# Grouping the fp32r and the bf16 matmuls of a split-precision product: a two-layer adaptive FFN on eight cores

## The chip, the cores and the metric

The kernel runs on eight cores of one Trainium2 chip, each core on its own eighth of the batch (8 of 64 batch elements, 512 rows). Nothing is exchanged between cores. The time is that of the slowest core, in device microseconds.

## The reference, cut to what matters

```python
# layer 0: a mixture of 8 kernels per batch element, chosen by a small MLP of cond_128
att   = softmax(mlp(cond_128))                       # per batch element, 8 weights
y     = einsum('boi,bih->boh', einsum('bk,koi->boi', att, weight), x) + att @ bias_k
# 64 experts of rank 16, the best 16 of them per row, gated
G     = gates(top_k(y @ Wr.T, 16))                   # softmax of the 16 best scores
h     = einsum('nd,krd->nkr', y, A)                  # 64*16 = 1024 columns
x     = x + 2.0 * einsum('nkr,kdr->nd', h * G[:, :, None], B)
# layer 1: a grouped convolution of 9 taps, a dense product with an int8-valued matrix
z     = conv(x, weight) + ctx
x     = x + z @ (qw * sw).T + bias
```

## The kernel before, in words

All large products are in float32 accuracy by splitting: each operand is cut into a high part kept as fp32r and a low rest, and a product is the sum of three: high x high and low x high, both in fp32r, and high x low, in bf16. In each triple all three matmuls have a stationary operand of 128x128 and stream 512 columns into one PSUM bank. A core's rows are four quarters t = 0..3 of 128 rows (T = 4).

The stages that the change touches:

- The product with A is formed in two halves of 512 columns. The first half, `step(c)` (L875), goes chunk by chunk (c = 0..7, of 128 inputs each) and for each chunk does the four x_hi matmuls, then the four x_lo, then the four bf16 ones. The second half is `rest_of(t, chunks)` (L892): for each quarter t it runs over the chunks and for each chunk over the three parts (`hidden_part`, L869: part 0 x_hi, part 1 x_lo, both against a_hi; part 2 the bf16 copy of x_hi against a_lo). For t = 0 it is called in two pieces of four chunks with small score matmuls between (L1047 to L1057), for t = 1, 2, 3 in one piece of eight (24 matmuls).
- `mixed(t)` (L910) multiplies the result with the mixed kernel matrix, in matmuls of 256 and 128 columns. `mixed(1)` (L1072) comes behind the last `rest_of` and waits for p_lo of all quarters: ScalarE first copies the finished bank to p_hi (L439), then VectorE forms p_lo (L610).
- `project(t)` (L922) multiplies the gated result with B. Each quarter has two halves h of 512 output columns, and each half eight chunks c with two fp32r matmuls (`lead`: L928 hg_hi, L929 hg_lo, against b_hi) and one bf16 matmul (`rest`: L933, hg_bf against b_lo). In the first quarter all leads of both halves come first and the sixteen rests at the end, since B's low part is still being made; in quarters 1 to 3 the three matmuls of a chunk follow one another. VectorE drains a half (L658, L662) and frees its bank for the next quarter (`x1_sb`); hg_lo is VectorE's (L641), hg_bf GpSimd's (L386).
- Behind them come `convolve(t)` (L959) and `quantized(t)` (L986), the latter in fp32r matmuls alone.

TensorE runs its list in the order in which the code writes it; a wait holds back all that stands behind it. The order is written out by hand from L1047 to L1092. Loads and stores are issued by SyncE in a written order of their own, each waiting for the buffer it overwrites.

Of the kernel before, what the change touches and what calls it, by code (L numbers as in the profile page):

```python
# [21 lines left out]
def adaln_ffn_core(nc, x, xa, mlp, rowvec, mixk, wr, a1, an, b, q, conv_taps, sw, bias, out):  # L22
# [12 lines left out]
    LC = L // P  # L35
    KX = wr.shape[1] // LC
    JC = an.shape[0]
# [3 lines left out]
    KH = JC // 2  # L41
# [19 lines left out]
    with ExitStack() as ctx:  # L61
# [140 lines left out]
        P1 = (6, 7, 0, 1)  # L202
# [6 lines left out]
        def sem(name):  # L209
            return ctx.enter_context(nc.semaphore(name))  # L210
# [24 lines left out]
        hg_hi_sb, hg_lo_sb, hg_bf_sb = sem("hg_hi_sb"), sem("hg_lo_sb"), sem("hg_bf_sb")  # L235
# [32 lines left out]
        def a_lo_of(c):  # L268
            return a_lo[:, c, :]
# [593 lines left out]
        def _(pe):  # L863
# [5 lines left out]
            def hidden_part(bank, c, t, part, first, final):  # L869

                w, v = (x_hi, x_lo, x_bf)[part], a_lo_of(c) if part == 2 else a_hi[:, c, :]
                return pe.matmul(ps[:, bank, :], w[:, c, t * P:(t + 1) * P], v,  # L872
                                 start=(first and part == 0), stop=(final and part == 2))
# [18 lines left out]
            def rest_of(t, chunks):  # L892

                for c in chunks:
                    if t == 0:
                        pe.wait_ge(a1_lo_sb, c + 1)
                    for part in range(3):
                        last = hidden_part(P1[t], c, t, part, c == 0, c == LC - 1)
                if chunks[-1] == LC - 1:
                    last.then_inc(p_ps, 1)  # L900

# [20 lines left out]
            def project(t):  # L922

                ts = slice(t * P, (t + 1) * P)

                def lead(h, c):
                    hs = slice(h * HALF, (h + 1) * HALF)
                    pe.matmul(ps[:, X1[h], :], hg_hi[:, c, ts], b_hi[:, c, hs], start=(c == 0), stop=False)  # L928
                    pe.matmul(ps[:, X1[h], :], hg_lo[:, c, ts], b_hi[:, c, hs], start=False, stop=False)  # L929

                def rest(h, c):
                    hs = slice(h * HALF, (h + 1) * HALF)
                    return pe.matmul(ps[:, X1[h], :], hg_bf[:, c, ts], b_lo[:, c, hs], start=False, stop=(c == JC - 1))  # L933

                for h in range(2):
                    if t >= 1:
                        pe.wait_ge(x1_sb, 2 * (t - 1) + h + 1)
                    for c in range(JC):
                        if h == 0 and c % KH == 0:
                            pe.wait_ge(hg_lo_sb, 2 * t + c // KH + 1)  # L940
                        if h == 0 and t == 0:
                            pe.wait_ge(b_hi_sb, c + 1)
                        lead(h, c)
                        if t >= 1:
                            if h == 0 and c % KH == 0:
                                pe.wait_ge(hg_bf_sb, 2 * t + c // KH + 1)
                            last = rest(h, c)
                    if t >= 1:
                        last.then_inc(x1_ps, 1)
                if t == 0:  # L950
                    pe.wait_ge(hg_bf_sb, 2)
                    for h in range(2):
                        for c in range(JC):
                            if h == 0:
                                pe.wait_ge(b_lo_sb, c + 1)
                            last = rest(h, c)
                        last.then_inc(x1_ps, 1)
# [54 lines left out]
            for t in range(T):  # L1012
                at = LOGITS + t * NK
                pe.wait_ge(h_own_sb, t + 1)
                last = pe.matmul(ps[:, SMALL, at:at + NK], h_own[:, t, :], mlp_sb[:, W2:W2 + NK], start=False, stop=(t == T - 1))  # L1015
# [28 lines left out]
            for t in range(T):  # L1044
                last = pe.matmul(ps[:, SMALL, S_PRE + t * KX:S_PRE + (t + 1) * KX], sc_t[:, t * P:(t + 1) * P], stack2[:, :], start=True, stop=True)  # L1045
            last.then_inc(s_pre_ps, 1)
            rest_of(0, range(0, LC // 2))  # L1047
            pe.wait_ge(agg_b_sb, 1)
            pe.wait_ge(rsw_sb, 1)
            pe.wait_ge(s_pre_sb, 1)  # L1050
            pe.wait_ge(agg_w_sb, T)
            for t in range(T):
                at = SC + t * KX
                pe.matmul(ps[:, SMALL, at:at + KX], agg_w[:, t, :], s_pre[:, t, :], start=True, stop=False)  # L1054
                last = pe.matmul(ps[:, SMALL, at:at + KX], agg_b[:, t, :], rsw[:, :], start=False, stop=True)
            last.then_inc(sc_ps, 1)
            rest_of(0, range(LC // 2, LC))  # L1057
            rest_of(1, range(LC))
            pe.wait_ge(agg_lo_sb, T)
            pe.wait_ge(agg_bf_sb, T)  # L1060
# [5 lines left out]
            for t in range(T):  # L1066
                last = pe.transpose(ps[:, G_T, t * P:(t + 1) * P], gates[:, t, :, :].rearrange("p u k -> p (u k)"), ident[:, :])
# [3 lines left out]
            pe.wait_ge(p_lo_sb, 2 * T)  # L1071
            mixed(1)  # L1072
            project(0)
            pe.wait_ge(h_sum, 4)
            mixed(2)
            project(1)
            pe.wait_ge(h_sum, 6)
            mixed(3)
            project(2)
            pe.wait_ge(taps_lo_sb, 1)  # L1080
            pe.wait_ge(taps_bf_sb, 1)
# [88 lines left out]
```

## Time and profile before

| | us |
|---|---|
| median of 3 runs (165.04 to 183.66) | 165.24 |
| profiled execution, its own time | 165.32 |
| its span, first to last instruction of the slowest core (core 2) | 163.5 |
| TensorE busy in the span | 155.8 |
| VectorE / ScalarE / GpSimd busy | 120.4 / 69.9 / 20.9 |
| spans of the eight cores | 160.9 to 163.5 |

The span is 1.8 us shorter than the execution's time; this much lies around it, before the first and after the last instruction. Busy times are sums over one core. Matmul durations in the trace are latencies: consecutive matmuls overlap in the pipeline, so what one of them costs is read from start to start, or from end to end, and not from its duration.

### The profile page before, as it was taken

The numbers are of one execution on the slowest core, as the hardware profiler recorded it, in microseconds if no ns is written. First come the engines' busy times: TensorE is split into PE (matmuls) and PEld (weight loads), VectorE is DVE, ScalarE is ACT, GpSimd is POOL, SyncE is SP. The second block draws the span as 40 slices with busy tenths as digits, with TensorE's granted clock in tenths as the row PEclk, the third lists the DMA queues.
The fourth block names the chain that finished last, engine by engine and source line by source line (L and its number), as shares of the span: only waits on it lengthen the run. The fifth ranks groups of instructions, "written<-read, shape, count | busy, mean of one in ns | idle before, by whom it ended". The sixth has DMA issues, their size and how long they took to land.

```text
span 163.5 us, 2108 instructions; the slowest of 8 cores (160.9 to 163.5 us)
## 1 busy us (share of the span) xinstructions
PE 155.8 (95%) x771; PEld 107.5 (66%) x779; DVE 120.4 (74%) x219; ACT 69.9 (43%) x121; POOL 20.9 (13%) x20
## 2 busy tenths in 40 slices
PE   6899999999999998799999999999999999999990
PEld 2377656776756564677565575585578898888880
DVE  1370999995997966999692799778839878887111
ACT  3884997699778453208835305002200502202000
POOL 2000030000000000425050554031005000000000
PEclk9999999999999999879999999999999999999999
DMA  6899999999478999394588370261144063120311
GB/s 146 225 311 343 288 359 338 335 330 345 145 232 247 297 325 258 112 347 162 151 217 265 81 181 8 55 163 38 35 93 131 2 137 122 45 87 0 128 64 64
DMA packets 16332, 29.48 MB, mean 180 GB/s; under 512 B 1218, under 2 KB 9538, under 8 KB 16322
## 3 DMA queue, kind: packets, MB, share of 16 engines
q1 hardware_dynamic: 16322, 29.35, 59.7%
q8 instruction: 6, 0.10, 0.3%
q14 instruction: 4, 0.03, 0.1%
HBM read 25.15 MB, written 4.20 MB: 179 GB/s over the span
## 4 chain that ended last, share of the span: by engine, by line
PE 94%; ACT 2%; DVE 1%; issue 1%; ACTq 0%
PE ps L872 28%; PE ps L995 18%; PE ps L928 10%; PE ps L929 9%; PE ps L933 8%; PE ps L968 5%; PE ps L916 3%; PE ps L973 2%; PE ps L905 2%; PE ps L918 1%; PE ps L867 1%; ACT L483 1%; PE ps L1045 1%; PE ps L1054 1%; PE ps L1015 1%
## 5 line engine op out<-in xcount | busy, mean ns | idle before, releaser
L928 PE MATMUL ps<-b_hi,hg_hi 128*128 128x512 f32 x64 | 34.7, 542 | 0.0
L872 PE MATMUL ps<-a_hi,x_hi 128*128 128x512 f32 x64 | 28.6, 509 | 0.3 <-ACT a_hi L418 0.3
L929 PE MATMUL ps<-b_hi,hg_lo 128*128 128x512 f32 x64 | 25.9, 404 | 0.0
L995 PE MATMUL ps<-q_hi,z_lo 128*128 128x512 f32 x64 | 25.2, 394 | 0.0
L995 PE MATMUL ps<-q_hi,z_hi 128*128 128x512 f32 x64 | 25.0, 391 | 0.0
L481 ACT ACTIVATE z_hi<-z 128x512 fp32r<-128x512 f32 x8 | 4.6, 624 | 39.9 <-DVE z L686 39.9
L872 PE MATMUL ps<-a_hi,x_lo 128*128 128x512 f32 x64 | 21.4, 395 | 0.0
L933 PE MATMUL ps<-b_lo,hg_bf 128*128 128x512 bf16 x60 | 21.0, 387 | 0.1
L872 PE MATMUL ps<-a_lo,hg_bf 128*128 128x512 bf16 x60 | 19.5, 386 | 0.1
L386 POOL CAST hg_bf<-hg_hi 128x512 bf16<-128x512 f32 x8 | 9.1, 1168 | 57.7 <-DMA bias_bc<-bias 45.4
L933 PEld LDWEIGHTS ps<-b_lo,hg_bf 128*128 128x128 bf16 x64 | 6.1, 96 | 14.9 <-issue 13.2
L872 PEld LDWEIGHTS ps<-a_hi,x_hi 128*128 128x128 f32 x64 | 12.7, 203 | 2.7 <-ACT a_hi L418 1.2
L929 PEld LDWEIGHTS ps<-b_hi,hg_lo 128*128 128x128 f32 x64 | 12.7, 198 | 1.9
L872 PEld LDWEIGHTS ps<-a_lo,hg_bf 128*128 128x128 bf16 x64 | 5.6, 97 | 12.7 <-issue 10.3
L872 PEld LDWEIGHTS ps<-a_hi,x_lo 128*128 128x128 f32 x64 | 12.4, 194 | 2.2
L995 PEld LDWEIGHTS ps<-q_hi,z_lo 128*128 128x128 f32 x64 | 12.0, 188 | 2.7
L928 PEld LDWEIGHTS ps<-b_hi,hg_hi 128*128 128x128 f32 x64 | 13.2, 207 | 0.8
L995 PEld LDWEIGHTS ps<-q_hi,z_hi 128*128 128x128 f32 x64 | 12.0, 188 | 2.5
L658 DVE SCALAR_TENSOR_TENSOR x_ph<-ps,xb 128x512 f32<-128x512 f32 x8 | 8.5, 1068 | 6.5 <-PE ps L933 6.5
L390 POOL TENSOR_TENSOR xb<-xb,bias_bc 128x1024 f32<-128x1024 f32 x4 | 9.6, 2396 | 26.5 <-DVE xb L662 26.5
L968 PE MATMUL ps<-taps,runs_hi 128*128 128x256 f32 x64 | 12.5, 306 | 0.0
L700 DVE SCALAR_TENSOR_TENSOR xb<-ps,sw_bc,xb 128x512 f32<-128x512 f32 x8 | 6.0, 749 | 7.8 <-PE ps L995 7.8
(131 smaller groups left out, 264.7 us busy)
## 6 DMA issues: line engine op xcount, KB each, us to landing
raw<-q SPq DMA_DIRECT2D x8, 512.0 KB, 8.3
slot<-xa SPq DMA_DIRECT2D x7, 512.0 KB, 9.7
slot<-an SPq DMA_DIRECT2D x4, 512.0 KB, 16.1
slot<-b SPq DMA_DIRECT2D x4, 512.0 KB, 16.1
raw<-an SPq DMA_DIRECT2D x4, 512.0 KB, 11.8
raw<-b SPq DMA_DIRECT2D x4, 512.0 KB, 5.3
xb<-x SPq DMA_DIRECT2D x4, 512.0 KB, 9.9
x_phases<-x_ph SPq DMA_DIRECT2D x4, 512.0 KB, 4.5
```

Of the source, the lines that this page charges most:

```text
L386: pool.tensor_copy(hg_bf[:, cs, ts], hg_hi[:, cs, ts].bitcast(f32)).then_inc(hg_bf_sb, 1)
L390: pool.tensor_tensor(xb[:, t, :], xb[:, t, :], bias_bc[:, :], ALU.add).then_inc(x1_bias, 1)
L481: act.activation(z_hi[t % 2][:, hs, :], z[:, hs, :], ACT.Copy).then_inc(z_hi_sb, 1)
L658: dve.scalar_tensor_tensor(out=x1_ph[:, :, h * HALF // PH:(h + 1) * HALF // PH].rearrange("p h m -> p m h"), in0=ps[:, X1[h], :].rearrange ...
L700: dve.scalar_tensor_tensor(out=xs, in0=ps[:, Y[h], :], scalar=sw_bc[:, 0:1], in1=xs, op0=ALU.mult, op1=ALU.add).then_inc(y_sb, 1)
L872: return pe.matmul(ps[:, bank, :], w[:, c, t * P:(t + 1) * P], v, start=(first and part == 0), stop=(final and part == 2))
L916: pe.matmul(ps[:, bank, at:at + 2 * P], p_hi[:, t, ks], agg_hl[:, t, :, :].rearrange("p u n -> p (u n)"), start=True, stop=False)
L928: pe.matmul(ps[:, X1[h], :], hg_hi[:, c, ts], b_hi[:, c, hs], start=(c == 0), stop=False)
L929: pe.matmul(ps[:, X1[h], :], hg_lo[:, c, ts], b_hi[:, c, hs], start=False, stop=False)
L933: return pe.matmul(ps[:, X1[h], :], hg_bf[:, c, ts], b_lo[:, c, hs], start=False, stop=(c == JC - 1))
L968: return pe.matmul(ps[:, Z[bt] + g // 2, at:at + 2 * P], runs_hi[:, bt * NG + g, s:s + M], taps[:, s, g, :, :].rearrange("p u n -> p (u n) ...
L995: last = pe.matmul(ps[:, Y[h], :], w[:, c, :], q_hi[:, c, hs], start=(c == 0 and part == 0), stop=(c == LC - 1 and part == 1))
```

## The change

In `rest_of` the loop over the chunks does only parts 0 and 1 (fp32r), and a second loop over the same chunks does part 2 (bf16). In `project` of the quarters 1 to 3 all sixteen leads of a half come first and its eight rests behind them; the wait for GpSimd's bf16 copy, which stood at the first rest of either group of four chunks, stands once ahead of the first rest and asks for both. The number and form of the matmuls stay.

```diff
@@ rest_of
                 for c in chunks:
                     if t == 0:
                         pe.wait_ge(a1_lo_sb, c + 1)
-                    for part in range(3):
-                        last = hidden_part(P1[t], c, t, part, c == 0, c == LC - 1)
+                    for part in range(2):
+                        hidden_part(P1[t], c, t, part, c == 0, False)
+                for c in chunks:
+                    last = hidden_part(P1[t], c, t, 2, False, c == LC - 1)
                 if chunks[-1] == LC - 1:
                     last.then_inc(p_ps, 1)
@@ project
                         lead(h, c)
-                        if t >= 1:
-                            if h == 0 and c % KH == 0:
-                                pe.wait_ge(hg_bf_sb, 2 * t + c // KH + 1)
+                    if t >= 1:
+                        if h == 0:
+                            pe.wait_ge(hg_bf_sb, 2 * t + 2)
+                        for c in range(JC):
                             last = rest(h, c)
-                    if t >= 1:
                         last.then_inc(x1_ps, 1)
```

(The last line shown, the increment of x1_ps, stands behind the loop over the rests, once a half, as before.)

## Rows read from the trace of the kernel before

**Rows 1.** The page: granted TensorE clock in forty slices; the chain that ended last.

```profile
PEclk9999999999999999879999999999999999999999
...
PE 94%; ACT 2%; DVE 1%; issue 1%; ACTq 0%
```

**Rows 2.** Timeline, core 2, end of rest_of(3): start us, us, engine, line, [idle before].

```profile
64.95 0.60 ACT L439 ACTIVATE p_hi<-ps 128x512 fp32r<-128x512 f32 x1 [2.80 <-PE ps L872]
...
65.58 0.69 DVE L610 TENSOR_TENSOR p_lo<-ps,p_hi 128x512 bf16<-128x512 f32 x1 [1.56 <-ACT p_hi L439]
...
66.42 0.36 PE L916 MATMUL ps<-agg_hl,p_hi 128*128 128x256 f32 x1 [1.50 <-DVE p_lo L610]
```

**Rows 3.** Cores (span, mean granted clock); busy times and clock of a stretch, core 2.

```profile
core 0: 160.9 us, clock 1.000
core 1: 163.3 us, clock 0.990
core 2: 163.5 us, clock 0.990
core 3: 163.4 us, clock 0.990
core 4: 163.0 us, clock 0.997
...
core 7: 161.5 us, clock 1.000
...
68.54:71.64 3.10, 3.10 (x9) 2.47 (x9) 3.10 (x8) 0.00 (x0) 2.02 (x2) 0.51 0.70 253
```

(After the stretch and its length: busy us and count of PE, PEld, DVE, ACT, POOL, then the granted clock, the DMA share and GB/s.)

**Rows 4.** The chain, core 2 (start, length): rest_of(3), quantized(0) and quantized(1).

```profile
59.37 5.56 PE ps L872 x24
...
124.26 7.47 PE ps L995 x32
...
134.79 7.26 PE ps L995 x32
```

**Rows 5.** Timeline, core 2, project(1): second chunk, and the sixteenth (fourteen triples on).

```profile
83.26 0.58 PE L928 MATMUL ps<-b_hi,hg_hi 128*128 128x512 f32 x1
...
92.96 0.58 PE L928 MATMUL ps<-b_hi,hg_hi 128*128 128x512 f32 x1
```

**Rows 6.** Timeline, core 2, project(0): first and last of nineteen leads, then the rests.

```profile
73.03 0.39 PE L929 MATMUL ps<-b_hi,hg_lo 128*128 128x512 f32 x1
...
77.11 0.39 PE L929 MATMUL ps<-b_hi,hg_lo 128*128 128x512 f32 x1
77.56 3.40 PE L933 MATMUL ps<-b_lo,hg_bf 128*128 128x512 bf16 x15
```

**Rows 7.** Timeline, core 2, steps 4 and 5: bf16, then eight fp32r, then bf16.

```profile
23.82 1.04 PE L872 MATMUL ps<-a_lo,hg_bf 128*128 128x512 bf16 x4
...
25.63 1.09 PE L872 MATMUL ps<-a_hi,x_lo 128*128 128x512 f32 x4
26.56 1.04 PE L872 MATMUL ps<-a_lo,hg_bf 128*128 128x512 bf16 x4
```

**Rows 8.** Timeline, core 2: what the reordered matmuls and their successors wait for.

```profile
40.74 0.68 DVE L584 TENSOR_TENSOR a_lo<-slot,a_hi 128x512 bf16<-128x512 f32 x1
...
41.08 0.41 PE L1054 MATMUL ps<-s_pre,agg_w 128*128 128x64 f32 x2
...
91.09 2.15 POOL L386 CAST hg_bf<-hg_hi 128x512 bf16<-128x512 f32 x2 [6.03 <-ACT hg_hi L464]
...
93.60 0.68 DVE L662 SCALAR_TENSOR_TENSOR xb<-ps,xb 128x512 f32<-128x512 f32 x1
...
95.72 0.48 PE L928 MATMUL ps<-b_hi,hg_hi 128*128 128x512 f32 x1
```

**Rows 9.** Core 0: project(2)'s first matmul (timeline); TensorE's longest wait (waits).

```profile
93.57 0.48 PE L928 MATMUL ps<-b_hi,hg_hi 128*128 128x512 f32 x1
...
PE ps L916 <- DVE p_lo L610: 1.5, 1, 1.5
```

## The prediction, made before the changed kernel was run

> **What bounds the kernel now.** I read the page first. TensorE is 94% of the chain that ended last [rows 1], so the kernel is a list of matmuls, and what counts is the spacing from one to the next. Next I looked for the places where TensorE waits. Behind the start there is one: at the end of rest_of(3) it stands idle for 1.50 us while ScalarE makes p_hi and VectorE p_lo [rows 2]. Both had been idle before that, for 2.80 and 1.56 us, so they are waiting for TensorE: when rest_of ends sooner, this pair starts sooner, and the stall moves without growing. Third, the clock: the page's row of granted clock dips in one place only, and core 2 has 0.51 of full speed (the lower level, 1.2 GHz) from 68.54 to 71.64 us, right behind that idle [rows 3]. Cores 1 and 3 have the same mean clock of 0.990; core 0 has 1.000 and ends 2.6 us earlier. The slowest cores are the ones with the stretch.
>
> Then the spacing itself. In the interleaved order, the eight triples of rest_of(3) take 5.56 us, 0.695 us each [rows 4], and fourteen of project(1) take 92.96 - 83.26 = 9.70 us, 0.693 each [rows 5]: 231 ns a matmul. The kernel already has the grouped order elsewhere. In project(0), eighteen steps from lead to lead take 77.11 - 73.03 = 4.08 us, 227 ns each; the fifteen recorded rests take 3.40 us, with the last one's 0.38 us of latency off 3.02 us for fourteen steps, 216 ns each [rows 6]. So a bf16 matmul behind a bf16 matmul is 15 ns cheaper than the average of the mixture, and an fp32r matmul in a settled run about 4 ns.
>
> **The change part by part.** No matmul goes and none is added. No DMA is issued or moved, and nothing on the lists of SyncE, GpSimd, VectorE or ScalarE changes. 80 triples change their order: 4 x 8 in rest_of and 3 x 2 x 8 in project. Now they cost 80 x 0.693 = 55.44 us. They become eleven groups (five in rest_of, as its first quarter is in two pieces, and six halves in project).
>
> The 80 bf16 matmuls: 216 ns each in a run. The first one behind fp32r is dearer: the four rests of step 5 end at 26.56 + 1.04 = 27.60, the fp32r ones ahead of them at 25.63 + 1.09 = 26.72, so four take 0.88 us, and with three at 216 the first took 232 [rows 7]. That gives 80 x 0.216 + 11 x 0.016 = 17.46 us. This term is firm, as both its prices come from the same operation and shape.
>
> The 160 fp32r matmuls: no row shows sixteen of this form directly behind eight bf16 ones, so this price is bounded. Below: the settled run of project(0), 227 ns [rows 6]. Above: quantized(0), a run of 32 fp32r matmuls of the same shape that never settles, 7.47 / 32 = 233 ns, while quantized(1) with its 7.26 / 32 = 227 is at the low end [rows 4]. The nearest row is step 5, eight fp32r behind a bf16 group: they end 26.72 - (23.82 + 1.04) = 1.86 us behind it, 232.5 ns each [rows 7]. I take the first eight of a run near that and the rest near 227, so 229.5 on average: 160 x 0.2295 = 36.72 us. The ends are 160 x 0.2267 = 36.27 and 160 x 0.2334 = 37.34.
>
> The sum: 17.46 + 36.72 = 54.18 us against 55.44, a gain of 1.26 us, with 0.64 and 1.71 at the ends. About 0.77 of it lies in project (0.13 a half), the rest in rest_of.
>
> By rule, the Trainium skill ("TensorE: Matmul & The Clock Gate", Back-to-back issue gap) gives a spacing that knows only the column count and the clock, 512 / 2.4 + 2.5 = 215.8 ns as an estimate. The bf16 run agrees with it [rows 6]; the fp32r runs at the full clock do not (227 and more), nor does the mixture at 231. Read strictly it would make the order worth nothing, and the gain 0; if grouped fp32r came down to it too, the gain would be 55.44 - 240 x 0.2158 = 3.6 us. The measured rows decide against both.
>
> Does the gain get through? Each wait behind a reordered matmul has to be covered.
>
> - In rest_of(0) the waits for a1_lo come a little sooner in the list, after two matmuls a chunk instead of three. The last of these rests, chunk 7, ends at 40.74 + 0.68 = 41.42 [rows 8], and its matmul comes behind the score matmuls that begin at 41.08 and take over 1 us, and after six more. No cost. The score matmuls themselves wait for s_pre, which stands ahead of that rest on VectorE's list and so is done about when it starts, 0.3 us before them; this piece's gain is 0.04 us. Without that cover this piece's gain would be lost, no more.
> - In project the wait for hg_bf now asks for both casts at once, but sixteen matmuls in. For project(2) GpSimd ends them at 91.09 + 2.15 = 93.24, and the quarter begins at 95.72 [rows 8], so the wait is hidden by 2.5 us plus sixteen matmuls. Behind it stand the eight rests, and VectorE's drain behind those. Without cover it would cost what is missing of the second cast, 1.1 us at most.
> - The second group of hg_lo is needed after eight matmuls, not twelve, and each quarter needs the bank that VectorE drains. On VectorE's list hg_lo(2) stands ahead of that drain, and the drain ends at 93.60 + 0.68 = 94.28, 1.44 us before project(2) begins [rows 8]. The gain up to there is some 0.7 us. If VectorE moved with TensorE not at all, 0.7 us of cover would remain. Core 0 bears it out: it begins project(2) 2.15 us earlier (93.57) and has no wait longer than the 1.5 us ahead of mixed(1) [rows 9].
>
> So I take the whole 1.26 us as gained on every core. The profiled execution is 165.32 us (163.5 of span, 1.8 around it), 0.1 us off the median of 165.24, and the sum gives 164.0 us on either.
>
> **The rivals.**
>
> *The fp32r runs never settle* (0.14): sixteen at 233 ns as in quantized(0). For it: step 5 shows 232.5 behind bf16. Against it: project(0) settles. The gain is 0.64 us, the time 164.7.
>
> *The spacing does not follow the order, or the gain turns into a wait* (0.06): 165.3. For it: the 1.50 us idle shows that TensorE does wait for VectorE, and VectorE is busy until shortly before. Against it: the 216 ns of two grouped stretches and core 0's freedom from waits. The Trainium skill's rule above, which has no order in it, would give this time.
>
> *The low clock goes away on all cores* (0.05): then the slowest core is one like core 7, 161.5 of span, and not core 2, 163.5 [rows 3]: 2.0 us less, 162.0 us. Against it: the idle and the short matmuls of mixed(1) stay as they are, and at least three cores fall there. A core like core 4, which ends at 163.0 with a mean clock of 0.997 [rows 3], would eat up most of it.
>
> *A second low stretch on a core that already has one* (0.06), the case on the other side: the idle comes some 0.5 us sooner, and the low clock begins earlier or is granted twice. Price: from 68.54 to 71.64 the nine matmuls that touch the stretch take 3.10 us [rows 3], eight at 227 ns would take 1.8, and some 0.2 us of mixed(1) run slow ahead of it: about 1.5 us. 164.0 + 1.5 = 165.5 us, slower than before by 0.2. It decides as soon as such a stretch costs more than the 1.26 gained. Against it: no core of the trace has two, and behind mixed(1) TensorE never stops.
>
> **How the numbers follow.** The likeliest case (0.69) is 164.0 us; its own range, from the fp32r bounds with 0.3 us for which core comes last, is 163.3 to 164.7. The range for 8 in 10 adds the unsettled run with the same 0.3 us above, and 0.2 us below, by which the cores with the stretch differ: 163.1 to 165.0. It leaves out the vanished low clock below, and the lost gain and the second low stretch above, 0.17 together. 2% is 3.3 us, about what a measurement of this kernel can tell from no change. Faster by more needs 161.9 or less: the low clock gone and a gain above its middle, or grouped fp32r matmuls that run below every row read here, 0.06 in all. Slower by more needs 168.5: only two extra low stretches on one core would cost that, 0.02. Within 2%: 0.92.
>
> **What would show it.** Right: project(1), from its first matmul to the first of mixed(3), takes about 0.26 us less; L933 stands in runs with 216 ns from start to start; the 0.58 us latency of L928 [rows 5] remains only behind the rests, once a half; in the chain the pieces of rest_of with 24 matmuls lose about 0.13 us each; the 1.50 us idle ahead of L916 stays at 1.5; some cores still have their low clock behind it. Wrong: leads spaced at 233 ns or more through a whole run; a new idle before L928 released by VectorE or GpSimd; an idle ahead of mixed(1) that has grown by the gain; a low clock at another place or on no core at all.

## The result, and the profile after

Four runs of the changed kernel have a median of 163.8 us, four of the kernel before beside them 165.3; the ratio is 0.9903, with an interval of 0.9883 to 0.9922. One execution of each kernel, at 183 us, is left out of the ratio: in that of the changed kernel cores 4 and 5 have a mean granted clock of 0.835, and every execution of third_fp32r below has such cores. By the ratio the gain is 1.6 us and by the 2% bound no change; the forecast was 164.0 us, within 163.1 to 165.0. The profiled execution took 163.74 us, 1.58 less than before, and its span is 162.0. The page, part by part (span, granted clock in forty slices, chain):

```profile
span 162.0 us, 2116 instructions; the slowest of 8 cores (159.1 to 162.0 us)
...
PEclk9999999999999999999999999999999999999999
...
PE 92%; DMA 4%; ACT 1%; DVE 1%; issue 0%; SPq 0%
```

The dip of the clock in [rows 1] is gone from this page, but only because another core now comes last. The cores, with span and mean granted clock:

```profile
core 0: 161.9 us, clock 0.989
...
core 5: 159.1 us, clock 1.000
core 6: 162.0 us, clock 1.000
core 7: 161.2 us, clock 0.989
```

In [rows 3] the slowest cores had the low stretch behind mixed(1). Here cores 0, 1 and 7 have it, and core 6, which has not, still ends last.

The matmuls' spacing first, in the timeline of core 6 (lines are two higher than before: L918 opens a mixed quarter, L930 and L931 are the leads, L935 the rests):

```profile
67.83 0.35 PE L918 MATMUL ps<-agg_hl,p_hi 128*128 128x256 f32 x1 [1.50 <-DVE p_lo L610]
...
80.41 0.47 PE L918 MATMUL ps<-agg_hl,p_hi 128*128 128x256 f32 x1
...
86.00 0.39 PE L931 MATMUL ps<-b_hi,hg_lo 128*128 128x512 f32 x1
86.22 1.90 PE L935 MATMUL ps<-b_lo,hg_bf 128*128 128x512 bf16 x8
87.78 0.58 PE L930 MATMUL ps<-b_hi,hg_hi 128*128 128x512 f32 x1
88.19 0.39 PE L931 MATMUL ps<-b_hi,hg_lo 128*128 128x512 f32 x1
...
89.58 0.39 PE L931 MATMUL ps<-b_hi,hg_lo 128*128 128x512 f32 x1
...
91.39 0.39 PE L931 MATMUL ps<-b_hi,hg_lo 128*128 128x512 f32 x1
91.62 1.90 PE L935 MATMUL ps<-b_lo,hg_bf 128*128 128x512 bf16 x8
93.17 0.47 PE L918 MATMUL ps<-agg_hl,p_hi 128*128 128x256 f32 x1
```

Read from end to end. The leads end at 86.39 and the eight rests at 88.12: 1.73 us, 216 ns each, the first of them included. The next eight leads end at 89.97 (1.85 us, 231 ns each) and the last eight at 91.78 (1.81 us, 226 ns each): 228.8 ns over the sixteen. The long first lead, 0.58 us, stands behind the rests only. From mixed(2) to mixed(3) it takes 93.17 - 80.41 = 12.76 us, where before it took 13.05 (L916 at 80.61 and at 93.66). The idle of 1.50 us ahead of mixed(1) is the one of [rows 2], unchanged.

The chain of the same core (start, length) answers to [rows 4]:

```profile
60.92 5.42 PE ps L872 x24
...
123.17 7.47 PE ps L997 x32
...
133.70 7.26 PE ps L997 x32
```

Every reordered stage is shorter by the same amount on all eight cores, to about 0.02 us and with one exception, measured between the ends of matmuls: rest_of's four quarters from 22.36 to 21.85 us in all, project(1) and project(2) 13.05 to 12.76 each, and from the convolution's first matmul to the last matmul of all (project(3) lies in it) 52.66 to 52.35. That is 0.51 + 0.89 = 1.40 us a core. The exception is core 3, whose project(2) takes 12.81 us: its first lead stands right behind the end of VectorE's drain (91.71 + 0.67 = 92.38; timeline). It costs 0.05 us on a core that ends at 159.7, and it is the only new wait of TensorE seen in these stages.

```profile
91.71 0.67 DVE L662 SCALAR_TENSOR_TENSOR xb<-ps,xb 128x512 f32<-128x512 f32 x1
...
92.43 0.50 PE L930 MATMUL ps<-b_hi,hg_hi 128*128 128x512 f32 x1
```

Why, then, is core 6 last? Its start, in its timeline (the six fillers are the warm-up ahead of the first step):

```profile
4.95 2.72 PE L867 MATMUL ps<-filler 128*128 128x512 bf16 x6
8.29 2.08 PE L872 MATMUL ps<-a_hi,x_hi 128*128 128x512 f32 x4 [0.62 <-ACT a_hi L418]
10.16 1.91 PE L872 MATMUL ps<-a_hi,x_lo 128*128 128x512 f32 x4
11.87 1.92 PE L872 MATMUL ps<-a_lo,hg_bf 128*128 128x512 bf16 x4
```

It stands idle for 0.62 us behind the warm-up, until ScalarE has the first a_hi, and then runs four fp32r matmuls in 11.87 - 10.16 = 1.71 us, 427 ns each: the spacing of the lower clock. Core 5 waits 0.34 us there, its second four (the ones with x_lo) take 0.92, and it begins mixed(1) 2.87 us before core 6 (its timeline):

```profile
64.96 0.35 PE L918 MATMUL ps<-agg_hl,p_hi 128*128 128x256 f32 x1 [1.50 <-DVE p_lo L610]
```

The other six cores begin mixed(1) between 65.00 and 66.26 us. So the late start costs 1.6 to 2.9 us, as much as the low stretch or more (on core 0, from the start of mixed(1) to that of mixed(2), 14.20 us in place of 12.58: 1.6 us). Core 4 of the kernel before had the same late start (0.80 us idle, first four matmuls 2.08 us); it was the one core of [rows 3] with a mean clock of 0.997 and a span of 163.0.

The books of the two profiled executions: VectorE's last instruction begins at 158.78 us on core 6, at 159.87 on core 2 before, 1.09 us earlier. Project gives 0.89 of that, and the low stretch that core 6 lacks 1.61 (its mixed(1) to mixed(2) takes 12.58 us from start to start, core 2's took 14.19); but core 6 reaches mixed(1) 1.41 us later (67.83 against 66.42), though rest_of gave it 0.51. Another 0.4 us of the span lies behind that instruction, in the last write.

### The profile page after: what moved, and what is told of

The parts are those of the page before. It is cut to its first block, busy times and chain, and to the rows that moved or that the text cites. A ratio compares the mean times of both kernels' runs of the same rounds, so it can differ in the third digit from the quotient of the medians.

```text
span 162.0 us, 2116 instructions; the slowest of 8 cores (159.1 to 162.0 us)
## 1 busy us (share of the span) xinstructions
PE 154.7 (96%) x779; PEld 112.0 (69%) x779; DVE 120.7 (75%) x219; ACT 70.1 (43%) x121; POOL 20.6 (13%) x20
## 4 chain that ended last, share of the span: by engine, by line
PE 92%; DMA 4%; ACT 1%; DVE 1%; issue 0%; SPq 0%
PE ps L872 29%; PE ps L997 18%; PE ps L930 9%; PE ps L931 9%; PE ps L935 9%; PE ps L970 5%; DMA slot<-xa 4%; PE ps L918 3%; PE ps L975 2%; PE ps L907 2%; PE ps L920 1%; PE ps L1047 1%; PE ps L1056 1%; PE ps L1017 1%; PE ps L1057 1%; DVE xb L700 0%
## 5 line engine op out<-in xcount | busy, mean ns | idle before, releaser
L930 PE MATMUL ps<-b_hi,hg_hi 128*128 128x512 f32 x64 | 25.8, 403 | 0.0
L931 PE MATMUL ps<-b_hi,hg_lo 128*128 128x512 f32 x64 | 25.0, 390 | 0.0
L872 PE MATMUL ps<-a_hi,x_hi 128*128 128x512 f32 x64 | 23.7, 433 | 0.6 <-ACT a_hi L418 0.6
L872 PE MATMUL ps<-a_hi,x_lo 128*128 128x512 f32 x64 | 22.0, 406 | 0.0
L872 PE MATMUL ps<-a_lo,hg_bf 128*128 128x512 bf16 x64 | 17.0, 397 | 0.0
L935 PE MATMUL ps<-b_lo,hg_bf 128*128 128x512 bf16 x64 | 15.0, 380 | 0.0
L930 PEld LDWEIGHTS ps<-b_hi,hg_hi 128*128 128x128 f32 x64 | 12.1, 188 | 2.7
L931 PEld LDWEIGHTS ps<-b_hi,hg_lo 128*128 128x128 f32 x64 | 12.0, 188 | 2.4
L464 ACT ACTIVATE hg_hi<-stage 128x512 fp32r<-128x512 f32 x8 | 4.8, 628 | 16.0 <-DVE stage L634 16.0
```

The costliest lines, as they stand in the source:

```text
L464: act.activation(hg_hi[:, half * KH:(half + 1) * KH, t * P:(t + 1) * P], stage[:, half, :, :], ACT.Copy).then_inc(hg_hi_sb, 1)
```

## The experiments

**Either half alone.** rest_only keeps the diff's first part, project_only its second.

> Only rest_of is grouped; project stays interleaved. If the order sets the spacing and nothing waits in exchange (theory), rest_of(3) takes 5.42 us as in the changed kernel (5.56 before), and mixed(2) to mixed(3), which holds project(1), stays at 13.05 us; the gain on every core is 0.50 us of the 1.39. If the gain of the changed kernel came as one piece, for instance because VectorE or the drains got ahead (rival), the part in rest_of would show up as a longer idle ahead of mixed(1) than 1.50 us.

> Only project(1) to project(3) are grouped; rest_of stays interleaved. Theory: rest_of(3) stays at 5.56 us, the stretches mixed(2) to mixed(3) and mixed(3) to convolve(0) fall from 13.05 to 12.76 us each, the gain on every core is 0.89 us. Rival (the early part of the gain is what lets project run freely): less than 0.2 us a quarter.

rest_only took 164.79 us, project_only 164.67; a run of the kernel before on the same chip took 165.87. In rest_only rest_of(3) takes 5.42 us and project(1) is as before, on core 7 (timeline):

```profile
80.53 0.47 PE L918 MATMUL ps<-agg_hl,p_hi 128*128 128x256 f32 x1
...
93.58 0.47 PE L918 MATMUL ps<-agg_hl,p_hi 128*128 128x256 f32 x1
```

In project_only rest_of(3) takes 5.57 us and project(1) 12.76, on core 3:

```profile
81.30 0.47 PE L916 MATMUL ps<-agg_hl,p_hi 128*128 128x256 f32 x1
...
94.06 0.47 PE L916 MATMUL ps<-agg_hl,p_hi 128*128 128x256 f32 x1
```

By the stages the two gains are separate and add up; the times, of one execution each, can't show that. What neither theory had: in rest_only, on core 3, whose TensorE is ahead of most others, project(2) waits (timeline, all engines):

```profile
89.05 1.06 ACT L460 ACTIVATE q_hi<-raw 128x1024 fp32r<-128x1024 int32 x1 [0.17 <-DMA raw<-q]
...
90.66 1.71 DVE L641 TENSOR_TENSOR hg_lo<-stage,hg_hi 128x512 fp32r<-128x512 f32 x2 [5.72 <-ACT hg_hi L464]
...
93.20 0.67 DVE L662 SCALAR_TENSOR_TENSOR xb<-ps,xb 128x512 f32<-128x512 f32 x1
...
93.92 0.50 PE L930 MATMUL ps<-b_hi,hg_hi 128*128 128x512 f32 x1 [0.39 <-DVE xb L662]
```

VectorE had been idle for 5.72 us ahead of hg_lo(2), which comes behind ScalarE's conversions of q on ScalarE's list, and those wait for q's loads. The loads need not come sooner when TensorE does: this core's last conversion of q begins at 89.05 with mixed(1) at 65.61, core 1's at 87.01 with mixed(1) at 65.20. So the drain L662 is late for it. project(2) takes 13.66 us there in place of 13.05. project_only has the same wait on core 5 (0.48 us; 13.48 in place of 12.76). Neither core is the last, so it costs nothing.

**What makes the order worth something.** groups_of_4 forms groups half as long: four chunks' leads, then their four rests, in both places. third_fp32r leaves the order before and gives the third product of each triple in project(1) to project(3) fp32r operands, so that all 48 matmuls of a quarter have one type; it leaves out the product with the low part of B and has a lead twice instead.

```diff
@@ groups_of_4, project (rest_of likewise)
                         lead(h, c)
+                        if t >= 1 and c % 4 == 4 - 1:
+                            if h == 0 and c % KH == 4 - 1:
+                                pe.wait_ge(hg_bf_sb, 2 * t + c // KH + 1)
+                            for d in range(c - 4 + 1, c + 1):
+                                last = rest(h, d)
@@ third_fp32r, on the kernel before
-                            last = rest(h, c)
+                            last = rest(h, c) if t == 0 else third(h, c)
...
+                def third(h, c):
+                    hs = slice(h * HALF, (h + 1) * HALF)
+                    return pe.matmul(ps[:, X1[h], :], hg_hi[:, c, ts], b_hi[:, c, hs], start=False, stop=(c == JC - 1))
```

> Both places grouped, but in groups of four triples (eight fp32r, four bf16) instead of eight. Theory of runs: a bf16 matmul costs 216 ns behind another bf16 and 231 otherwise, and fp32r needs about a dozen matmuls behind a bf16 group to come down from 231 to 227 ns, so the fp32r part gains nothing: mixed(2) to mixed(3) takes 13.05 - 12 x 0.015 = 12.87 us. Theory of switches: each pair of changes between the types costs the same, 0.29 us over 14 pairs = 21 ns; 12 pairs gone give 13.05 - 0.25 = 12.80 us. The changed kernel has 12.76, the one before 13.05.

> The interleaved order of before, but in project(1) to project(3) the third matmul of a chunk is an fp32r one (hg_hi with b_hi once more) instead of the bf16 one with the low part of B; the product so lacks that part and has its lead twice. If it is the mixing of the two types that costs (theory), 48 fp32r matmuls in one run come near 227 ns: mixed(2) to mixed(3) falls to about 12.85 us without any grouping. If the third matmul of a chunk is dear whatever its type, or each chunk's new operands are (rival), it stays at 13.05 us or goes up.

groups_of_4 took 164.54 us; project(1) on its core 0 (timeline) takes 12.86 us:

```profile
80.22 0.47 PE L919 MATMUL ps<-agg_hl,p_hi 128*128 128x256 f32 x1
...
93.08 0.47 PE L919 MATMUL ps<-agg_hl,p_hi 128*128 128x256 f32 x1
```

So the gain falls from 0.29 to 0.19 us a quarter. A fixed price for each switch from one type to the other would have given 12.80; a price that falls along an fp32r run (231 ns in its first eight, 226 behind them) gives 12.87. Half as long a run never reaches its cheap part.

The time of third_fp32r isn't compared; the stage is read on core 2, whose mean granted clock is 1.000 (timeline):

```profile
78.17 0.47 PE L916 MATMUL ps<-agg_hl,p_hi 128*128 128x256 f32 x1
...
91.23 0.28 PE L916 MATMUL ps<-agg_hl,p_hi 128*128 128x256 f32 x1
```

From end to end that is 91.51 - 78.64 = 12.87 us: 48 fp32r matmuls are 0.18 us cheaper than 32 fp32r and 16 bf16 ones mixed, though a bf16 matmul in a run is cheaper than an fp32r one. It is the mixing that costs. The third matmul has another stationary tile here, too, and the next experiment shows that a tile's place can matter; but the changed kernel has the same tiles as before, and only their order differs.

**Why quantized(0) never settles.** The likeliest rival rested on its 233 ns. z_moved puts the tiles z, z_hi0 and z_lo0 in front of runs_hi and runs_lo in memory and changes no instruction; the stationary operands of quantized(0) and (2) then begin at another offset, and so do the two runs tiles, which convolve reads.

```diff
-        runs_hi = sb("runs_hi", [P, BT * NG, M + 1], f32r, late_at)
-        runs_lo = sb("runs_lo", [P, BT * NG, M + 1], bf16, late_at)
         z = sb("z", [P, PH, P], f32, late_at)
...
+        runs_hi = sb("runs_hi", [P, BT * NG, M + 1], f32r, late_at)
+        runs_lo = sb("runs_lo", [P, BT * NG, M + 1], bf16, late_at)
```

> The changed kernel with the tiles z, z_hi0 and z_lo0 laid ahead of the two runs tiles in memory, by which they come to stand at a multiple of 128 bytes instead of 64 bytes behind one; nothing else. Theory: whether an fp32r run settles at 227 ns or stays at 233 hangs on where its stationary tiles lie, as quantized(1) and quantized(3), with their own tiles, settle in both kernels: then quantized(0) falls from 7.47 to 7.26 us, and convolve(0) to the end from 52.35 to 51.93 us. Rival: it hangs on what ran just before (the rhythm left by convolve): quantized(0) stays at 7.47 us.

The chain of z_moved (163.64 us):

```profile
120.50 7.26 PE ps L997 x32
...
130.82 7.26 PE ps L997 x32
...
141.14 14.53 PE ps L997 x64
```

All of them run at 227 ns now, and from the convolution to the end it takes 51.93 us in place of 52.35. So the price of quantized(0) lay in where tiles are stored, not in the order of what ran before it. That it is its own stationary tiles, and not the runs tiles, fits quantized(3): with tiles of its own it settled in the changed kernel right behind quantized(2), which did not. The row was no evidence for the rival. Two placements were tried. By the sizes of the tiles moved past they lie 6,208 bytes apart (48 x 128 + 64); which property of the place matters was not taken further.

**The low stretch.** idle_filled fills the idle ahead of mixed(1) with five bf16 matmuls that write to a bank no longer read.

```diff
             pe.wait_ge(g_t_sb, 1)
+            for n in range(5):
+                pe.matmul(ps[:, P1[0], :], a_lo[:, n, 0:P], a_lo[:, n, :], start=True, stop=True)
             pe.wait_ge(p_lo_sb, 2 * T)
```

> The changed kernel with five bf16 matmuls of 512 columns, whose result is not used, in the 1.50 us idle ahead of mixed(1). If the idle is what brings the low clock (theory), no core has a mean clock of 0.99, and mixed(1) to mixed(2), which holds project(0), takes 12.7 us on all cores instead of 14.3 on those with the stretch; the slowest core is then one that starts late or one whose project(2) waits for VectorE, 0.3 to 1.0 us under the changed kernel: 162.8 to 163.5 us. If the low clock follows from the many cores working at once or from the short matmuls of mixed(1) (rival), some cores still take 14.3 us there and the time stays at 163.8.

163.78 us, ratio 0.9906 (0.9876 to 0.9937): as without it, and outside the 162.8 to 163.5 expected. Its timeline on core 7, which ends last (161.5 us):

```profile
65.69 1.24 PE L1074 MATMUL ps<-a_lo 128*128 128x512 bf16 x5
67.27 0.39 PE L918 MATMUL ps<-agg_hl,p_hi 128*128 128x256 f32 x1 [0.33 <-DVE p_lo L610]
```

The mechanism holds: no core has the stretch, all clocks are 0.998 or more, and mixed(1) to mixed(2) takes 12.61 to 12.66 us on all eight, from start to start. One profile alone would not show this, as halves_joined below keeps the idle and has no stretch either; but in the twenty executions behind the ratios of the four kernels with the idle filled (this one and three below) no core's mean clock is under 0.995, while the changed kernel has cores at 0.989 in each of the three behind its own. But core 7 waited 0.68 us for its first step, the longest of all, and started late. Taking the low stretch away leaves the end to the late starter.

**Longer groups.** halves_joined puts both halves' leads together (32) and then all sixteen rests.

```diff
-                    if t >= 1:
-                        if h == 0:
-                            pe.wait_ge(hg_bf_sb, 2 * t + 2)
-                        for c in range(JC):
-                            last = rest(h, c)
-                        last.then_inc(x1_ps, 1)
...
+                pe.wait_ge(hg_bf_sb, 2 * t + 2)
+                for h in range(2):
+                    for c in range(JC):
...
+                        last = rest(h, c)
+                    last.then_inc(x1_ps, 1)
```

> The changed kernel with both halves of a projection joined in the quarters 1 to 3: sixteen leads into each bank, then the sixteen rests, as project(0) has it. Theory of runs: one dear bf16 matmul (0.016 us) and one settling of an fp32r run (about 0.03 us) less a quarter: mixed(2) to mixed(3) 12.71 us instead of 12.76. Theory of switches: one pair less, 0.02 us: 12.74. The first half is drained later by 1.7 us; if that is no longer covered (rival), project(2) or project(3) shows an idle released by VectorE's L662 and the stretch is longer than 12.76.

163.31 us in one run; project(1) takes 12.72 us on core 7 (77.84 to 90.56), 0.04 less than with separate halves. The two price rules had given 12.71 and 12.74, too close together to be told apart here. The wait found in rest_only is there again, on core 0 (timeline):

```profile
92.33 0.67 DVE L662 SCALAR_TENSOR_TENSOR xb<-ps,xb 128x512 f32<-128x512 f32 x1
...
93.06 0.50 PE L930 MATMUL ps<-b_hi,hg_hi 128*128 128x512 f32 x1 [0.51 <-DVE xb L662]
```

**All of it together, and the start.** all_three joins idle_filled and z_moved and puts hg_lead(2) ahead of ScalarE's last conversions of q. all_four adds one filler to the warm-up, warm_up_9 adds three.

```diff
-            for n in range(LC):
+            for n in range(5):
                 q_float(n)
             hg_lead(2, 0)
             hg_lead(2, 1)
+            for n in range(5, LC):
+                q_float(n)
...
-            keep_clock(6)
+            keep_clock(7)
```

(The last two lines are all_four's; warm_up_9 has keep_clock(9) there.)

> The changed kernel with the idle filled, the z tiles moved, and ScalarE's copies of hg for project(2) put ahead of its last three conversions of q, which wait for loads. If the reasons found so far are right, every core saves 0.42 us in the quantized stages, no core has the low stretch, and project(2) has no wait on VectorE: 162.2 to 162.9 us, about 1.5% under the kernel before. If the filled idle does nothing and the late start of some cores sets the end, 163.4.

> The kernel with all three further edits (idle filled, z tiles moved, two copies of hg ahead of the last conversions) and one more warm-up matmul ahead of the first step (7 instead of 6). In the profiles so far every core with 0.34 us between its warm-up and its first step has the full clock by 11.2 us; those with 0.5 us or more have it between 8.0 and 14.2. Theory: the idle ahead of the first step, which a late load makes longer, is what grants the clock late, and the late cores set the end; then no core ends its steps later than 39.5 us (40.2 before), at a price of up to 0.4 us on the others, and the time is 162.6 to 163.2 us against 163.6. Rival: the clock is granted when it is granted, and one more matmul only costs its 0.43 us: 163.7 to 164.0 us.

> As the kernel before it in this study, with nine warm-up matmuls instead of seven, which last to about 9.0 us, as long as the latest first load seen so far (8.98). Theory: with no idle ahead of the first step no core is granted the full clock later than 11.2 us, and the steps end by 39.6 us on every core; cores with an early load lose up to 0.8 us to the warm-up, which is no matter as long as they do not come last: 162.6 to 163.3 us. Rival: some core is still granted the clock at 12 us or later and ends its steps at 40.5 or later, the time stays at 163.6 or goes up.

all_three: 163.61 us, ratio 0.9875 (0.9850 to 0.9901). The parts do what they should (project(2) takes 12.76 us on all cores, the wait on L662 is gone, the last stage takes 51.93), yet the time misses its expectation. Its last core, 5, in the timeline:

```profile
8.66 2.07 PE L874 MATMUL ps<-a_hi,x_hi 128*128 128x512 f32 x4 [0.80 <-ACT a_hi L418]
```

all_four: 163.96 us, ratio 0.9860 (0.9824 to 0.9897); it misses too. Seven cores end within 160.0 us, and core 0 at 162.2: on it a_hi came still later, and one filler more was not enough (timeline):

```profile
5.17 3.15 PE L869 MATMUL ps<-filler 128*128 128x512 bf16 x7
8.98 2.08 PE L874 MATMUL ps<-a_hi,x_hi 128*128 128x512 f32 x4 [0.66 <-ACT a_hi L418]
10.85 1.91 PE L874 MATMUL ps<-a_hi,x_lo 128*128 128x512 f32 x4
12.56 1.93 PE L874 MATMUL ps<-a_lo,hg_bf 128*128 128x512 bf16 x4
```

warm_up_9: 162.36 us, ratio 0.9803 (0.9784 to 0.9822), the best version: its interval lies wholly below that of the change alone, each against the kernel before on its own chip; against the 2% bound it is undecided. No core is idle ahead of its first step, and the spans draw together to 159.2 to 160.6 us. Its last core, 3, in the timeline:

```profile
5.25 4.00 PE L869 MATMUL ps<-filler 128*128 128x512 bf16 x9
8.69 2.27 PE L874 MATMUL ps<-a_hi,x_hi 128*128 128x512 f32 x4
10.75 1.28 PE L874 MATMUL ps<-a_hi,x_lo 128*128 128x512 f32 x4
11.88 1.04 PE L874 MATMUL ps<-a_lo,hg_bf 128*128 128x512 bf16 x4
```

With the fillers running up to the step, its second four matmuls take 11.88 - 10.75 = 1.13 us from start to start, and 12.56 - 10.85 = 1.71 on core 0 of all_four. Whether the idle that is gone or the two fillers more brought it, these runs do not separate.

## Why the prediction was right, and where it was not

**The bf16 term.** "216 ns each in a run" held. The 16 ns charged for the first one of a group did not show: eight rests took 1.73 us, 8 x 0.216.

**The fp32r term** was the one mis-sized, by a little: 228.8 ns over the second half of project(1) against 229.5. The shape was as assumed, a dearer first eight and a cheaper second (231 and 226 ns, where 232.5 and 227 were taken). On these sixteen leads this is 0.01 us, and the missing surcharge of the bf16 group 0.016 more; over both halves of project(1) the gain was 0.145 us a half, where 0.13 was forecast. Project gave 0.89 us for 0.77, rest_of 0.51 for 0.49, the whole 1.40 for 1.26.

**The mechanism** stands on three runs that could have gone against it: one type throughout removes the mixture's surcharge, groups half as long keep two thirds of the gain, longer ones add a little. The Trainium skill ("TensorE: Matmul & The Clock Gate", Back-to-back issue gap) gives the spacing that the prediction took, which follows from column count and clock, for matmuls by themselves, and puts a sustained stream of weight loads and matmuls at about 131 ns for 512 columns. Runs of bf16 agree with the first (216 ns); fp32r behind fp32r (226 to 233 ns) and the mixture (231 ns) don't, and no run here comes near the second. A rule without order can't tell any of these kernels apart.

**The cover.** The casts and the idle ahead of mixed(1) behaved as said, and in the changed kernel no wait appeared but the 0.05 us on core 3. But the sentence "If VectorE moved with TensorE not at all, 0.7 us of cover would remain" is wrong as a bound: it was read from core 2, with its low stretch. What stands ahead of the drain is tied to q's loads, and on cores that reach project(2) early the cover was used up: TensorE stood idle for 0.39 to 0.51 us on such cores of rest_only, project_only and halves_joined, and the stage took 0.61 to 0.75 us longer. It was harmless since those cores don't end last, which is luck and not the forecast's doing. "Core 0 bears it out" was one core, and the trace before had the contrary: on its core 7 the drain ended at 92.66 + 0.68 = 93.34 us, only 0.35 ahead of project(2) (timeline):

```profile
92.66 0.68 DVE L662 SCALAR_TENSOR_TENSOR xb<-ps,xb 128x512 f32<-128x512 f32 x1
...
93.69 0.48 PE L928 MATMUL ps<-b_hi,hg_hi 128*128 128x512 f32 x1
```

**Which core comes last.** The forecast took it that the slowest core keeps its low stretch. It did not: the last one is a late starter without it. The sum came out near the mark partly by luck, because both kinds of core end close together here (161.9 and 162.0). The rival in which the low clock vanishes was priced at 162.0 us; where idle_filled removed it on all cores the time was 163.8. Of that rival's own text the last sentence was the right one: "A core like core 4, which ends at 163.0 with a mean clock of 0.997 [rows 3], would eat up most of it." That core's start was in the trace before and should have entered the price.

**What stays open.** The last write's 0.4 us between the two profiled executions was not looked into. Why the low stretch falls on some cores and not on others with the same idle was not settled: behind 1.50 us it fell on five cores of project_only and on none of halves_joined. Why a change of type costs the matmuls around it was not found either; the runs show only that it goes with their order.

## What to carry to other kernels

Where fp32r and bf16 matmuls add up into one bank, try issuing them in runs by type, as long as the waits allow: here that was worth 0.15 us for eight triples, and no engine else had to change. With eight cores, price a stage on the slowest core only after reading what the second slowest lacks: two causes that hide each other, a low stretch and a late start, have to go together. And a cover read on one core is no bound where the covering engine hangs on loads that keep their own time.

## What the runs showed of the hardware that was not expected

- An fp32r run of 32 matmuls takes 7.47 or 7.26 us (233 or 227 ns each) by where tiles lie: moving its stationary tiles past the two runs tiles changed it, with no instruction changed.
- Along a run of fp32r matmuls behind bf16 ones the spacing falls from 231 to 226 ns between the first eight and the second (second half of project(1), core 6).
- Behind the warm-up an idle of 0.6 to 0.8 us left the next matmuls at 427 ns apart on the cores shown, and one of 0.34 us, on core 5 of the changed kernel, did not. It is no firm rule: on core 3 of rest_only 0.99 us went by and the second four matmuls of the step took 0.92 us, while on core 3 of all_three they took 1.35 us behind 0.34. The row of granted clock does not show this. Two stretches of the changed kernel, core 6 and core 0, each by busy times and clock as in [rows 3]:

```profile
8.29:13.24 4.95, 4.95 (x12) 3.02 (x13) 3.34 (x6) 3.70 (x7) 0.00 (x0) 1.00 1.02 325
```

```profile
68.10:71.55 3.45, 3.45 (x11) 2.74 (x11) 3.45 (x10) 0.00 (x0) 2.15 (x2) 0.52 0.96 331
```

In the first stretch the matmuls are 427 ns apart up to 11.87 us at least, as shown above, and it reads 1.00; in the second, behind mixed(1), most leads are 430 ns apart, and it reads 0.52. At the start of a program the spacing has to be read from the matmuls themselves.
